# Gate spreads of a fused MoE and convolution kernel as pairs of 64-row products

### Which function is being tuned?

```python
router_probs = jax.nn.softmax(x @ router_w + router_b, axis=-1)
top_p, top_i = jax.lax.top_k(router_probs, K)          # K = 2 of 8
top_p = top_p / jnp.sum(top_p, axis=-1, keepdims=True)
expert_out = jnp.einsum('bnd,edc->bnec', x, expert_w) + expert_b
gathered = jnp.take_along_axis(expert_out, top_i[..., None], axis=2)
return jnp.einsum('bnk,bnkc->bnc', top_p, gathered)
...
x = x + _L0_conv_ref(_ln_c(x), L0_conv_W)
t = t + _L0_ffn_ref(_ln_t(t), ...)
x = x + _L1_conv_ref(_ln_c(x), L1_conv_W)
t = t + _L1_ffn_ref(_ln_t(t), ...)
```

### What was edited?

Every spread product contracts over 64 rows in place of 128. The product of the first half of the tokens uses partitions 0 to 63 of `gate_c` and stands on the upper row half of the array; the product of the second half uses partitions 64 to 127 and stands on the lower one. Each half of the partitions holds every part of the gates once (rows 64 to 111 repeat the parts), and a second 0/1 matrix, `spread_low`, picks them there. `spread_low` is made once at the start by two further VectorE instructions, for which TensorE waits. The list of steps that are done so holds all eight; the order in `iteration` is as before.

```diff
+TILED_SPREADS = (0, 1, 2, 3, 4, 5, 6, 7)
...
+        spread_low = sb("spread_low", [P, N_E, C], BF16)
...
             nc.vector.tensor_copy(spread[:, :, :], spread_over(row_is[:, :], C)).then_inc(s_setup_v, 1)
+            dve.wait_ge(s_setup_v, 4)
+            nc.vector.tensor_reduce(row_is[C:P, :], ident[C:P, C:C + PARTS * g16].rearrange("p (n e) -> p e n", e=g16),
+                                    AX.X, ALU.add).then_inc(s_low, 1)
+            dve.wait_ge(s_low, 1)
+            nc.vector.tensor_copy(spread_low[C:P, :, :], spread_over(row_is[C:P, N_E:g16], C)).then_inc(s_low, 1)
...
             pe.wait_ge(s_setup_done, 1)
+            pe.wait_ge(s_low, 2)
...
                     wait(pe, s_z, G_STEPS * q + k)
-                    mm(g_ps[p], sel, gate_c[n][:, HALF * hb:HALF * hb + HALF], start=True, stop=True
-                       ).then_inc(s_g, 1)
+                    if k in TILED_SPREADS:
+                        rows = slice(C * p, C * p + C)
+                        half = spread_low[rows, 2 * a:2 * a + 2, :].rearrange("r e c -> r (e c)") if p else sel[rows, :]
+                        mm(g_ps[p], half, gate_c[n][rows, HALF * hb:HALF * hb + HALF], start=True, stop=True,
+                           tile_position=(C * p, 0)).then_inc(s_g, 1)
+                    else:
+                        mm(g_ps[p], sel, gate_c[n][:, HALF * hb:HALF * hb + HALF], start=True, stop=True
+                           ).then_inc(s_g, 1)
```

More of the change, by code:

```diff
@@ L224, in build @@
         s_gate_tr = sem("s_gate_tr")
+        s_low = sem("s_low")
         s_setup_done = sem("s_setup_done")
```

### What did one profiled run look like?

One profiled execution on the slowest core, in us unless ns is written; L12 is line 12 of the kernel. 1 busy time (PEld: TensorE's weight loads), 2 busy tenths in 40 slices (PEclk: granted clock), 3 DMA queues, 4 the chain that ended last, 5 costly groups with the idle time before them and its releaser, 6 DMA issues.

```text
span 1350.0 us, 19274 instructions
## 1 busy us (share of the span) xinstructions
PE 1209.4 (90%) x6382; PEld 602.8 (45%) x6474; DVE 1101.0 (82%) x2317; ACT 588.8 (44%) x1094; POOL 687.0 (51%) x675
## 2 busy tenths in 40 slices
PE   1688999999999999999999999999999999885244
PEld 1333444444544554444444554454544444442123
DVE  2478888888888888888889898898998998974764
ACT  1334444554444444444555545444544555523210
POOL 2345455555555555555555555555555554543254
PEclk9799999999999999999999999999999999999557
DMA  2010122122222122221112222222222111123700
GB/s 54 16 32 16 47 54 53 42 57 63 63 63 61 50 63 63 63 63 47 50 45 63 64 63 63 53 58 63 63 63 56 52 43 39 48 78 95 149 25 16
DMA packets 208848, 74.94 MB, mean 56 GB/s; under 512 B 138573, under 2 KB 208269, under 8 KB 208749
## 3 DMA queue, kind: packets, MB, share of 16 engines
q1 hardware_dynamic: 207469, 72.10, 20.9%
q0 software_dynamic: 1024, 1.57, 0.4%
q10 hardware_dynamic: 256, 0.03, 0.0%
HBM read 22.84 MB, written 50.86 MB: 55 GB/s over the span
## 4 chain that ended last, share of the span: by engine, by line
PE 79%; DVE 6%; issue 6%; POOL 5%; ACT 2%; SPq 1%; DMA 0%; POOLq 0%; DVEq 0%; ACTq 0%
PE banks L1154 36%; PE banks L1256 15%; PE banks L1128 13%; PE banks L1245 8%; PE banks L1289 1%; PE banks L1192 1%; DVE z_pair L780 1%; PE banks L1206 1%; PE banks L1230 1%; PE banks L1218 1%; POOL hat_tiles L482 1%; POOL hat L414 1%; POOL hat L422 1%; DVE ln_var L735 1%; POOL out_x L495 1%
## 5 line engine op out<-in xcount | busy, mean ns | idle before, releaser
L1154 PE MATMUL banks<-pair_tiles,conv_w 128*128 128x512 f32 x1260 | 590.7, 591 | 4.6 <-DVE pair_tiles L767 3.5
L780 DVE TENSOR_TENSOR z_pair<-banks,pair_tiles 128x1024 f32<-128x1024 f32 x256 | 312.5, 1221 | 81.9 <-PE banks L1245 80.0
L1154 PEld LDWEIGHTS banks<-pair_tiles,conv_w 128*128 128x128 f32 x1260 | 219.1, 192 | 162.3 <-issue 146.6
L1256 PE MATMUL banks<-z_pair,expert_pair_w 128*64 128x512 f32 x1024 | 241.3, 602 | 0.2 <-DVE z_pair L780 0.2
L434 POOL TENSOR_TENSOR rl<-rl,rs 128x128 f32<-128x128 f32 x32 | 13.0, 406 | 376.8 <-DVE rs L851 376.8
L735 DVE TENSOR_REDUCE ln_var<-square 128x16 f32<-128x1024 f32 x128 | 155.2, 1212 | 39.9 <-ACT square L533 38.1
L422 POOL TENSOR_TENSOR hat<-hat,ln_rstd 128x1024 f32<-128x1024 f32 x64 | 121.7, 1902 | 79.0 <-DVE ln_rstd L748 79.0
L560 ACT ACTIVATE pair_tiles<-banks 64x512 f32<-64x512 f32 x256 | 151.3, 591 | 18.2 <-PE banks L1128 12.2
L1245 PE MATMUL banks<-gate_c,spread 128*128 128x512 bf16 x420 | 133.2, 381 | 16.1 <-DVE z_pair L780 9.7
L422 POOL TENSOR_TENSOR hat_tiles<-hat_tiles,ln_rstd 128x1024 f32<-128x1024 f32 x64 | 121.6, 1901 | 15.3 <-DVE ln_rstd L748 15.2
L538 ACT ACTIVATE ln_dev<-ln_var,eps 128x16 f32<-128x16 f32 x128 | 39.4, 308 | 203.8 <-DVE ln_var L735 203.8
(11 more groups left out here) (187 smaller groups left out, 1498.2 us busy)
## 6 DMA issues: line engine op xcount, KB each, us to landing
pair_tiles<-in_x SPq DMA_DIRECT2D x32, 512.0 KB, 4.1
out_x<-x_t SPq DMA_DIRECT2D x32, 512.0 KB, 3.3
kept_rows<-x_t SPq DMA_DIRECT2D x64, 256.0 KB, 4.6
kept_rows<-hat SPq DMA_DIRECT2D x64, 256.0 KB, 3.4
pair_tiles<-in_L_ffn_weight SPq DMA_DIRECT2D x1, 2080.0 KB
conv_w<-in_L_conv_W SPq DMA_DIRECT2D x4, 80.0 KB, 2.5
bias_rest<-in_L_ffn_expert_b ACTq DMA_DIRECT2D x16, 2.0 KB
conv_w<-in_L_conv_W SPq DMA_DIRECT2D x4, 64.0 KB, 2.5
```

What stands on the lines that cost most here:

```text
L780: nc.vector.tensor_tensor(z_pair[k % Z_BUFS][:, :, :], banks[:, 2:4, :], pair_tiles[:, at:at + 2, HALF * hb:HALF * hb + HALF], ALU.mult).t ...
L1154: last = mm(conv_ps[l][:, :, lo:hi], conv_w[l][:, tap, :], src[:, :, lo + d:hi + d], start=(i == 0), stop=(i == len(SHIFTS) - 1))
L1256: mm(ffn_ps[hb][C * p:C * p + C, :], expert_pair_w[:, a, :], z_pair[k % Z_BUFS][:, p, :], start=False, stop=(a == EPAIRS - 1), skip_group_ ...
```

### How long did it take before?

| what | value |
|---|---|
| time, median of 3 | 1352.72 us (1351.84 to 1353.35) |
| the profiled execution | 1351.79 us, span 1350.0 us |
| granted TensorE clock, mean | 0.963 |
| TensorE matmul busy | 1209.4 us (90%) |
| TensorE weight load busy | 602.8 us (45%) |
| VectorE busy | 1101.0 us (82%) |
| ScalarE busy | 588.8 us (44%) |
| GpSimd busy | 687.0 us (51%) |
| share of PE in the chain that ended last | 79%, of which L1245 (the spreads) 15% |

### What happened to the run time?

The kernel now needs 0.8% less time.

The kernel takes 1340.74 us after the change (median of 4 runs, 1340.59 to 1343.84), 11.8 us less than the 1352.51 us of before on the same occasion: a ratio of 0.992, with a 95% interval from 0.990 to 0.994. The profiled execution has a span of 1339.0 us against 1350.0.

A forecast was written before the change was run, and what follows sets the result against it. TensorE was taken to bound the steady part. Five gains of 0.05 us less three losses of 0.04 make 0.13 us an iteration, 4 us over 32, less about 1 us setup: 1349 us expected, between 1334 and 1367.

The forecast's parts named there:

- TensorE bounds the loop, and the overlap saves 0.21 us a pair: Steady part: TensorE busy 37.84 of 38 us; two 64-row spreads together stream in 0.21 us, saving 55 us over 256 pairs.
- Changing costs about 0.1 us each way: From a spread to the expert products takes 0.52 us rather than 0.43, so 0.09 for going into tiled work.
- Where the pairs pay: Spreads 1, 2 and 7, between full-array neighbours, lose 0.04 us each; the other five, with a tiled neighbour, gain 0.05 each.
- The cost of leaving a pair: Behind each row pair, staggered second load and way back add 0.17 us, read from expert groups; 0.47 us between full-array neighbours.
- its other way: If the second load of a pair hides, each step saves 0.05 us more, and the time is about 1337 us.
- The setup: The two added setup instructions at the start may take back about 1 us.

### Why the direction and the range were right, and the size too small

The kernel took 1340.74 us after the change against 1352.51 before, where 1349 was forecast. The main cause of the 11.8 us is the overlap of the two products of a pair, less what it costs TensorE to change between the whole array and its halves. With the same 64-row products, but both on the same row half, the kernel took 1396.07 us rather than 1340.74: the overlap gives 55.3 us. The same kernel was 43.4 us slower than the one before the change, and that is the price of the changes, with 8.0 us for float32 groups that run slower right behind them. The difference is the result. The four runs of that kernel spread from 1391.53 to 1397.37 us, so both figures are known to a few us only.

**TensorE bounds the loop, and the overlap saves 0.21 us a pair: right.** The forecast took 55 us for 256 pairs, and 55.3 were measured. The Trainium skill, TensorE: Matmul & The Clock Gate, Part 3: Packing small matmuls, says that matmuls on different row groups run together with starts about 4 ns apart; the trace agrees, with 0.00 to 0.01 us between the two starts.

**Changing costs about 0.1 us each way: right.** The last full-array product of before ahead of an expert group took 0.1 us more than one ahead of a full-array group (0.52 us for two against 0.43), and a pair after the change is followed after 0.31 us, of which 0.21 are its stream. The kernel with both products on one half gives the same price for the program: 43.4 us less 8.0 for the slower float32 groups told of below (0.25 us x 32), over 11 additional changes x 32 = 352, is 0.10 us. The Trainium skill, TensorEngine Tiling (Array Packing), Tiling Modes, Key Properties, states that a change of tiling mode drains TensorE. By that rule each change should have a price of its own, and the trace agrees, with this 0.10 us.

**Where the pairs pay: right in kind.** The forecast was that a pair between two full-array groups loses a little and one with a tiled neighbour gains. An iteration has eight spreads. With pairs only at the three that stand between a full-array product and a tiled group (the third, fifth and eighth) the kernel took 1342.56 us, nearly the whole gain. With pairs at the other five alone it took 1352.08 against 1352.71, which is no difference. By the timelines of before and after, the three spreads between full-array products (the first, second and seventh) measured +0.03, 0.00 and +0.04 us, where +0.04 each was forecast; the first and seventh hold a cost that the forecast did not have, told of below.

**The cost of leaving a pair: mis-sized, and this is the step that failed.** The forecast sum was 4 us less, with about 1 us of it taken back by the setup: 1349 us. It priced a staggered second load and the way back together at 0.17 us, read from groups of expert products, which lie side by side on column halves. Measured behind a row pair was 0.10 us. So the three spreads with a tiled group behind them gained 0.12, 0.11 and 0.10 us rather than 0.05; 3 x 0.06 x 32 is 5.8 us. The forecast had named this as its other way, with 0.05 us more saved at each step and 1337 us.

There is no staggered load in the expert groups either. The rows of before show their first pair: one load and one product alone, then both of each, and last a later pair:

```profile
655.27 0.13 PEld L1256 LDWEIGHTS banks<-z_pair,expert_pair_w 128*64 128x64 f32 x1 [0.42 <-issue]
655.27 0.64 PE L1256 MATMUL banks<-z_pair,expert_pair_w 128*64 128x512 f32 x1
...
655.27 0.14 PEld L1256 LDWEIGHTS banks<-z_pair,expert_pair_w 128*64 128x64 f32 x2 [0.42 <-issue]
655.27 0.65 PE L1256 MATMUL banks<-z_pair,expert_pair_w 128*64 128x512 f32 x2
...
657.47 0.60 PE L1256 MATMUL banks<-z_pair,expert_pair_w 128*64 128x512 f32 x2
```

Two loads end 0.01 us after one, and two products 0.01 us after one, so the column halves start together as the row halves do. What the first pair has is 0.05 us more in each of its products (0.64 for one, 0.65 for both, against 0.60 for both later). The float32 turns have the same 0.05 us behind a change, and the bf16 spreads behind a change have about 0.01 (0.44 us for two, against 0.43). So 0.05 of the 0.17 us belonged to the float32 group, and the forecast charged it to a bf16 pair.

After the change both loads of a row pair stand at the same time, ahead of both products:

```profile
640.14 0.09 PEld L1257 LDWEIGHTS banks<-gate_c,spread 64*128 64x128 bf16 x1 [0.73 <-issue]
640.15 0.09 PEld L1257 LDWEIGHTS banks<-gate_c,spread_low 64*128 64x128 bf16 x1
```

The Trainium skill, TensorE: Matmul & The Clock Gate, Part 3: Packing small matmuls, What overlaps and what doesn't, says that a weight load overlaps a running product only if their row groups differ. The trace does not agree: before the change the second spread's load stands under the first spread's product, on the same 128 rows, and the two take only 0.43 us.

```profile
645.90 0.59 PE L1245 MATMUL banks<-gate_c,spread 128*128 128x512 bf16 x2
645.90 0.10 PEld L1245 LDWEIGHTS banks<-gate_c,spread 128*128 128x128 bf16 x1 [0.32 <-issue]
```

**What stands behind a pair: left out of the forecast.** A float32 full-array group is slower when it comes right after a change. Eight turns behind a pair have 1.09 us on their row rather than 1.04, and the two convolution products behind the sixth spread have 1.11 rather than 1.01. The rows of before had this too, with 1.09 us for the turns behind the experts and 1.04 elsewhere. It takes 0.05 us behind the first, fourth and seventh spreads and 0.10 behind the sixth, 0.25 in sum, or 8.0 us. It is why the sixth spread gained only 0.02 us, and the first and seventh lost a little while the second, with a bf16 product behind it, came out even. The excess grows with the mean weight load of the group: about 0.01 us at 97 ns (spreads of before), 0.05 at 136 and 141 (experts and turns), 0.10 at 192 (convolutions). That a longer load can't be hidden right after a change would fit this, but it wasn't isolated: no run changed the length of a load alone.

**Part of the nearness is luck.** With the slower float32 groups taken out, a pair cost 0.04 to 0.07 us less than forecast at every spread, 0.47 us an iteration or 15.0 us; the slower groups took back 8.0. The two misses have opposite signs, and their difference, 7.0 us, is most of the 8.3 by which 1349 us was too long.

**The setup: about 1 us forecast, nothing found.** The kernel with the pairs at the five steps that gain nothing has the two setup instructions and is not slower than before. After the change the first convolution product started at 29.7 us rather than 29.5, but the first pair's gate turns already at 68.96 us rather than 69.31.

### What carries over to other kernels?

Before small products are packed on parts of the array, count the changes between whole and tiled work that this adds to TensorE's order: here two 512-column bf16 products side by side save 0.21 us, and each change takes 0.10, so a pair amid full-array work gains nothing, and one that already has a tiled neighbour gains about 0.1, less 0.05 to 0.10 where that neighbour stands ahead of it and a float32 group behind it. Keep the price of a change apart from what the group behind it pays: a float32 group right behind a change took 0.05 to 0.10 us longer, a bf16 one about 0.01, so a price read off a float32 group is too high for bf16 products. A test with both products on the same half gives the overlap and the changes separately.

### What did the hardware show that was not expected?

- A row pair of 64 x 128 bf16 products had its two starts 0.00 to 0.01 us apart, and so had the expert pairs on column halves; the first expert pair of a group took 0.05 us longer than the later ones.
- Right after a change to the whole array, eight float32 turns took 1.09 us instead of 1.04, and two float32 convolution products 1.11 instead of 1.01; two bf16 spreads there took 0.44 instead of 0.43.
- Of eight pairs that all overlap fully, three brought 10.2 us and the other five 0.6 us, within the uncertainty of nothing.
